# Graph attention: norm split over two engines at its start, half of its end norms taken earlier, and the next stage's key products moved into its end

## The diff under test

At the start, VectorE norms five tiles and ScalarE three, as soon as scale and shift are there; GpSimd's two subtractions for the low weight parts wait for VectorE's five tiles; the constants of GpSimd come first, and its layer biases, in fewer wide copies, move into the third unit of the first chunk. TensorE turns the rows before the product of the last bias with the output weights. At the end, the first chunk's rows get their first norm, residual and the statistics of the second norm after VectorE's last graph layer work of the second chunk; after the chunk only four tiles are left for those. ScalarE takes six tiles of the last norm and VectorE two. Gamma is multiplied in as the mean is taken off, and the residual is added as the row is scaled. The narrow attention's two key products are TensorE's last work of graph attention. The narrow attention makes the key parts first, and adds up the last stage's weights for their scale after the first queries' low part.

```diff
@@ -1668,12 +1673,19 @@
             steps = Tally(pool, end_steps)
             steps.add(nc.gpsimd.memset(mask[:], 0.0))
             steps.add(nc.gpsimd.memset(ident_b[:], 0.0))
-            steps.add(nc.gpsimd.memset(bias[0][:], 0.0))
-            steps.add(nc.gpsimd.memset(bias[1][:], 0.0))
+            steps.add(nc.gpsimd.memset(b_picked[:], 0.0))
             given.wait(pool)
             nc.gpsimd.tensor_copy(lin_bb[:], lin_b[:].broadcast_to([P, P])).then_inc(wide_ready, 1)
             nc.gpsimd.memset(ones[:], 1.0).then_inc(wide_ready, 1)
             steps.step(nc.gpsimd.memset(ident_two[:], 0.0))
+            nc.gpsimd.affine_select(out=mask[:], in_=mask[:], compare_op=ALU.is_ge, fill=MASKED, base=0,
+                                    pattern=[[0, 2], [-1, P]], channel_multiplier=1).then_inc(const_done, 1)
+            nc.gpsimd.affine_select(out=ident_b[:], in_=ident_b[:], compare_op=ALU.not_equal, fill=1.0, base=0,
+                                    pattern=[[-1, P]], channel_multiplier=1).then_inc(const_done, 1)
+            steps.step(nc.gpsimd.affine_select(out=ident_two[:], in_=ident_two[:], compare_op=ALU.not_equal, fill=1.0,
+                                               base=0, pattern=[[0, 2], [-1, P]], channel_multiplier=1))
+            pool.wait_ge(xh_ready, 5)
             pool.wait_ge(w_hi_ready, 2)
             nc.gpsimd.tensor_tensor(wqk_lo[:, 1, :], w_qk[:, 1, :], wqk_hi[:, 1, :], ALU.subtract)\
                 .then_inc(w_lo_ready, 1)
@@ -1681,21 +1693,19 @@
             nc.gpsimd.tensor_tensor(wv_lo[:], wv[:], wv_hi[:], ALU.subtract).then_inc(w_lo_ready, 1)
             nc.gpsimd.memset(v_hi[:, :, :, GK], 1.0).then_inc(v_ones, 1)
             nc.gpsimd.memset(v_lo[:, :, :, GK], 0.0).then_inc(v_ones, 1)
-            nc.gpsimd.affine_select(out=mask[:], in_=mask[:], compare_op=ALU.is_ge, fill=MASKED, base=0,
-                                    pattern=[[0, 2], [-1, P]], channel_multiplier=1).then_inc(const_done, 1)
-            nc.gpsimd.affine_select(out=ident_b[:], in_=ident_b[:], compare_op=ALU.not_equal, fill=1.0, base=0,
-                                    pattern=[[-1, P]], channel_multiplier=1).then_inc(const_done, 1)
-            steps.step(nc.gpsimd.affine_select(out=ident_two[:], in_=ident_two[:], compare_op=ALU.not_equal, fill=1.0,
-                                               base=0, pattern=[[0, 2], [-1, P]], channel_multiplier=1))
-
-            steps.step(nc.gpsimd.tensor_copy(b_parts[:, :, 0, :], b_g[:]))
-            steps.step(nc.gpsimd.tensor_tensor(b_parts[:, :, 1, :], b_g[:], b_parts[:, :, 0, :], ALU.subtract))
-            for l in range(2):
+            def layer_biases():
+                steps.step(nc.gpsimd.tensor_copy(b_parts[:, :, 0, :], b_g[:]))
+                steps.step(nc.gpsimd.tensor_tensor(b_parts[:, :, 1, :], b_g[:], b_parts[:, :, 0, :], ALU.subtract))
                 for i in range(4):
                     row = slice(32 * i, 32 * i + 1)
-                    nc.gpsimd.tensor_copy(bias[l][row], b_parts[row, l, i % 2, :].unsqueeze(1)
-                                          .broadcast_to([1, HALF, GK])).then_inc(bias_ready, 1)
-            pool.wait_ge(bias_ready, 8)
+                    nc.gpsimd.tensor_copy(b_picked[row], b_parts[row, :, i % 2, :]).then_inc(bias_picked, 1)
+                pool.wait_ge(bias_picked, 4)
+                for l in range(2):
+                    nc.gpsimd.tensor_copy(bias[l][:], b_picked[:, l, :].unsqueeze(1).broadcast_to([P, HALF, GK]))\
+                        .then_inc(bias_ready, 1)
...
+                    if n == 2:
+                        layer_biases()
...
+                if ch == 0 and i == 0:
+                    pe.wait_ge(bias_ready, 2)
...
             given.wait(pe)
             for c in range(GPAIRS):
-                nc.tensor.matmul(bank[c // 4][:, (c % 4) * D:(c % 4 + 1) * D], lin_t[:], wo[:, c, :], start=True,
-                                 stop=True)
+                ins = nc.tensor.matmul(bank[c // 4][:, (c % 4) * D:(c % 4 + 1) * D], lin_t[:], wo[:, c, :], start=True,
+                                       stop=True)
+            ins.then_inc(lin_psum, 1)
+            for t in range(TILES):
+                if t in (3, 4):
+                    pe.wait_ge(xh_ready, t + 1)
+                elif t < 3:
+                    pe.wait_ge(xh_ready, 4)
+                else:
+                    pe.wait_ge(xh_scalar, t - 4)
+                ins = nc.tensor.transpose(bank[4 + t // 4][:, (t % 4) * P:(t % 4 + 1) * P], xh[:, t, :], g.ident[:])
+                if t % 4 == 3:
+                    ins.then_inc(xt_psum, 1)
             pe.wait_ge(wide_ready, 2)
             for c in range(GPAIRS):
                 ins = nc.tensor.matmul(bank[2][:, 0:D], lin_bb[:], wo[:, c, :], start=(c == 0), stop=(c == GPAIRS - 1))
             ins.then_inc(lin_psum, 1)
-            pe.wait_ge(xh_ready, 1)
-            transpose_rows(nc, pe, xh, None, g.ident[:], bank[4:6], xt_psum)
...
-            pe.wait_ge(bias_ready, 8)
             chunk(0)
             chunk(1)
+            g.narrow.wait(pe)
+            pe.wait_ge(drained, 48)
+            for half in range(2):
+                ins = nc.tensor.matmul(bank[4 + half], g.narrow.w[:, 1, :], g.ct[:, half * BANK:(half + 1) * BANK],
+                                       start=True, stop=True)
+            ins.then_inc(keys_done, 1)
...
             given.wait(act)
             nc.scalar.activation(wqk_hi[:, 0, :], w_qk[:, 0, :], ACT.Copy, scale=GK ** -0.5).then_inc(w_hi_ready, 1)
+            nc.scalar.copy(wqk_hi[:, 1, :], w_qk[:, 1, :]).then_inc(w_hi_ready, 1)
             norm_root(nc, act, nb, 1)
-            nc.scalar.copy(wqk_hi[:, 1, :], w_qk[:, 1, :]).then_inc(w_hi_ready, 1)
             nc.scalar.copy(wv_hi[:], wv[:]).then_inc(w_hi_ready, 1)
-            act.wait_ge(lin_psum, 1)
-            nc.scalar.copy(halves(lin_wo[:].rearrange("p c n -> p (c n)")), two_banks[0]).then_inc(lin_ready, 1)
-            nc.scalar.copy(const_rows[:], bank[2][:, 0:D]).then_inc(lin_ready, 1)
+            act.wait_ge(nb.scale_ready, 1)
+            for t in SCALAR_TILES:
+                nc.scalar.activation(xh[:, t, :], g.x[:, t, :], ACT.Identity, bias=nb.shift[:, t:t + 1],
+                                     scale=nb.rstd[:, t:t + 1]).then_inc(xh_scalar, 1)
             for j in range(2):
                 act.wait_ge(xt_psum, j + 1)
                 nc.scalar.activation(x_hi[:, j * BANK:(j + 1) * BANK], bank[4 + j], ACT.Copy, scale=gamma_in[:, 0:1])\
                     .then_inc(x_hi_ready, 1)
+            act.wait_ge(lin_psum, 1)
+            nc.scalar.copy(halves(lin_wo[:].rearrange("p c n -> p (c n)")), two_banks[0]).then_inc(lin_ready, 1)
+            act.wait_ge(lin_psum, 2)
+            nc.scalar.copy(const_rows[:], bank[2][:, 0:D]).then_inc(lin_ready, 1)
...
+            def half_root(k, ch):
+                some = slice(GT * ch, GT * ch + GT)
+                act.wait_ge(nb.var_ready, k)
+                nc.scalar.activation(nb.sd[:, some], nb.ve[:, some], ACT.Sqrt).then_inc(nb.sd_ready, 1)
+            def end_apply(k, tiles):
+                act.wait_ge(nb.scale_ready, k)
+                for t in tiles:
+                    nc.scalar.activation(g.x[:, t, :], xh[:, t, :], ACT.Identity, bias=nb.shift[:, t:t + 1],
+                                         scale=nb.rstd[:, t:t + 1])
...
+                else:
+                    half_root(2, 0)
...
-            norm_root(nc, act, nb, 2)
-            norm_finish(nc, act, nb, 3, xh, g.x)
+            half_root(3, 0)
+            half_root(4, 1)
+            end_apply(2, end_tiles(0))
+            half_root(5, 1)
+            end_apply(3, LAST_SCALAR)
...
-            norm_apply(nc, ends, nb, g.x, xh)
-            nc.vector.memset(diag[:], 0.0).then_inc(xh_ready, 1)
+            for t in VECTOR_TILES:
+                nc.vector.tensor_scalar(xh[:, t, :], g.x[:, t, :], nb.rstd[:, t:t + 1], nb.shift[:, t:t + 1], ALU.mult,
+                                        ALU.add).then_inc(xh_ready, 1)
+            ends.add(nc.vector.memset(diag[:], 0.0))
...
+            def end_stats(ch):
+                for t in end_tiles(ch):
+                    ends.add(nc.vector.bn_stats(nb.stats[:, t, :], xh[:, t, :]))
+                ends.settle()
+                for t in end_tiles(ch):
+                    ends.add(nc.vector.bn_aggr(nb.mv[:, t, :], nb.stats[:, t, :]))
+                ends.settle()
+                some = slice(GT * ch, GT * ch + GT)
+                nc.vector.tensor_scalar(nb.ve[:, some], nb.mv[:, some, 1], EPS, None, ALU.add).then_inc(nb.var_ready, 1)
+            def end_centre(ch):
+                for t in end_tiles(ch):
+                    ends.add(nc.vector.scalar_tensor_tensor(xh[:, t, :], y[:, t, :], nb.mv[:, t, 0:1], gamma_out[:],
+                                                            ALU.subtract, ALU.mult))
+            def inverse_root(k, ch):
+                some = slice(GT * ch, GT * ch + GT)
```

(82 more changed lines are left out.)

## The program it belongs to

```python
def _L1_attn_ref(x, gamma_in, Wq, Wk, Wv, gnn_w, gnn_b, lin_w, lin_b, Wo, gamma_out):
    ...
    xn = layer_norm(x, gamma_in)
    q = (xn @ Wq).reshape(b, n, HEADS, DHEAD).transpose(0, 2, 1, 3) * scale
    k = (xn @ Wk).reshape(b, n, HEADS, DHEAD).transpose(0, 2, 1, 3)
    v = (xn @ Wv).reshape(b, n, HEADS, DHEAD).transpose(0, 2, 1, 3)
    sim = jnp.einsum('bhid,bhjd->bhij', q, k)
    ...
    attn = jax.nn.softmax(sim.astype(jnp.float32), axis=-1)
    out = jnp.einsum('bhij,bhjd->bhid', attn, v)
    ...
    for l in range(GNN_DEPTH):
        h = feats @ gnn_w[l] + gnn_b[l]
        h = jnp.einsum('bij,bjd->bid', adj, h) / deg
        feats = jax.nn.gelu(h + feats, approximate=False)
    gnn_out = feats @ lin_w + lin_b
    out = out + gnn_out.reshape(b, HEADS, n, DHEAD)
    out = out.transpose(0, 2, 1, 3).reshape(b, n, HEADS * DHEAD)
    return layer_norm(out @ Wo, gamma_out)

def _L1_xattn_ref(q, k, v, Wq, bq, Wk, bk, Wv, bv, Wo, bo):
    query = _split_heads(q @ Wq + bq)
    key_ = _split_heads(k @ Wk + bk)
    value = _split_heads(v @ Wv + bv)
    ...
```

## Where the time went without the edit

| what | before |
| --- | --- |
| median of 3 runs (range) | 808.38 us (806.09 to 809.15) |
| the profiled execution: its own time, span | 810.03 us, 808.3 us |
| granted TensorE clock, mean of the span | 0.887 |
| busy: TensorE matmul, VectorE, ScalarE, GpSimd | 655.8, 572.3, 475.9, 361.2 us |
| graph attention's first instruction | 375.67 us |
| ScalarE at its start: root done, value weights rounded | 378.48, 380.36 us |
| GpSimd's copies of the layer biases | 387.30 to 392.56 us |
| second chunk, VectorE's last graph layer work ends | 650.49 us |
| second chunk, ScalarE's last two copies start; Gelu between them | 652.02, 656.05 us; 652.93 to 653.99 us |
| end, VectorE: statistics, means and variances (twice) | 1.65 and 0.64 us for eight tiles |
| end, VectorE: first norm, gamma, residual, five tiles of last norm | 2.14, 1.23, 1.22, 1.38 us |
| narrow attention: five steps from the values' bias to the rounded weights | 681.59 to 686.25 us |

### Profiler output for the unedited kernel

The page is one execution under the profiler, slowest core; times in us unless marked ns, Lnnn a source line. Parts: engine busy times, 40 slices in busy tenths (PEclk is TensorE's granted clock), DMA queues, the critical chain, the costliest instruction groups (busy, mean ns, idle before and its releaser), DMA issues. The chain is left out here.

```text
span 808.3 us, 19871 instructions
## 1 busy us (share of the span) xinstructions
PE 655.8 (81%) x8112; PEld 475.1 (59%) x8112; DVE 572.3 (71%) x1240; ACT 475.9 (59%) x746; POOL 361.2 (45%) x344
## 2 busy tenths in 40 slices
PE   6997789999999786874689798979978954999463
PEld 2333367778777675544367698847777942455232
DVE  4897578767786575367679769359977747688587
ACT  4563567777786532783479652558846333366466
POOL 6498377667765440443659700038840001455100
PEclk9799599999999976996789799989999996599767
DMA  7454500000000000000000000000000003300000
GB/s 245 159 208 144 162 2 3 2 3 3 2 4 3 2 1 1 1 2 0 1 2 2 2 1 3 2 1 2 2 2 2 2 1 100 109 2 1 1 0 27
DMA packets 19770, 24.50 MB, mean 30 GB/s; under 512 B 4488, under 2 KB 15952, under 8 KB 19680
## 3 DMA queue, kind: packets, MB, share of 16 engines
q1 hardware_dynamic: 19248, 23.23, 8.9%
q10 hardware_dynamic: 432, 0.01, 0.0%
HBM read 20.54 MB, written 2.69 MB: 29 GB/s over the span
## 5 line engine op out<-in xcount | busy, mean ns | idle before, releaser
L678 POOL TENSOR_TENSOR probs_lo<-probs,probs_hi 128x768 f16<-128x768 f32 x64 | 105.0, 1643 | 60.6 <-ACT probs L872 55.4
L929 DVE TENSOR_REDUCE max_cols<-banks 128x2 f16<-128x768 f32 x64 | 61.5, 962 | 20.4 <-PE banks L759 20.2
L871 ACT ACTIVATE probs_hi<-banks 128x768 f16<-128x768 f32 x64 | 51.8, 810 | 25.5 <-PE banks L781 25.1
L872 ACT ACTIVATE probs<-banks 128x768 f32<-128x768 f32 x64 | 51.5, 805 | 0.0
L2566 ACT ACTIVATE n_probs<-banks 128x1024 f32<-128x1024 f32 x32 | 32.7, 1023 | 31.4 <-PE banks L2492 31.3
L2427 POOL TENSOR_TENSOR n_max_diag<-n_identity_h,n_max_cols 128x512 f16<-128x512 f16 x32 | 33.3, 1039 | 39.6 <-DVE n_max_cols L2628 32.8
L1711 POOL TENSOR_TENSOR g_diag_products<-g_probs,identity_two 128x512 f32<-128x512 f32 x32 | 40.7, 1271 | 21.1 <-ACT g_probs L2025 13.0
L2628 DVE TENSOR_REDUCE n_max_cols<-banks 128x2 f32<-128x512 f32 x64 | 41.0, 683 | 10.8 <-PE banks L2468 10.6
L1704 POOL TENSOR_TENSOR g_values_lo<-g_values,g_values_hi 128x512 f16<-128x512 f32 x16 | 18.0, 1124 | 68.1 <-DVE g_values L2139 68.1
L800 PE MATMUL banks<-values_hi,probs_hi 128*128 128x65 f16 x384 | 41.8, 194 | 6.7 <-DVE out_normal L946 3.8
L1820 PE MATMUL banks<-g_values_hi,g_probs_cols_hi 128*128 128x65 f16 (+1 forms) x384 | 41.8, 199 | 2.8 <-DVE g_probs_cols_lo L2150 2.2
(11 more groups left out here) (531 smaller groups left out, 2321.7 us busy)
## 6 DMA issues: line engine op xcount, KB each, us to landing
c_wide<-ssm_c_rows SPq DMA_DIRECT2D x8, 512.0 KB, 4.0
abs_z<-ssm_c_rows SPq DMA_DIRECT2D x4, 512.0 KB, 3.8
soft_tail<-ssm_c_rows SPq DMA_DIRECT2D x4, 512.0 KB, 3.8
w_all<-in_L_ffn_w_dram SPq DMA_DIRECT2D x2, 512.0 KB
narrow_parts<-nk_parts SPq DMA_DIRECT2D x6, 128.0 KB, 3.1
narrow_parts<-nq_parts SPq DMA_DIRECT2D x6, 128.0 KB, 2.4
nk_terms<-narrow_parts SPq DMA_DIRECT2D x2, 384.0 KB, 3.6
nq_terms<-narrow_parts SPq DMA_DIRECT2D x2, 384.0 KB, 4.4
```

The lines of the kernel that those rows point to most:

```text
L678: nc.gpsimd.tensor_tensor(flat(e_lo[n % 3][:]), flat(e[n % 2][:]), flat(e_hi[n % 3][:]), ALU.subtract)\
L871: nc.scalar.activation(e_hi[n % 3][:], banks_of(("unit", n))[:, :, 0:KEYS], ACT.Exp, scale=DK ** -0.5)
L872: nc.scalar.activation(e[n % 2][:], banks_of(("unit", n))[:, :, 0:KEYS], ACT.Exp, scale=DK ** -0.5)\
L929: nc.vector.tensor_reduce(max_col[n % 2][:].rearrange("p (h n) -> p h n", h=2)[:, :, 0], row_banks[:, :, 0:KEYS], AX.X, ALU.max, negate=Tr ...
```

## Expected

In three serial stretches one engine's ordered list was taken to set the end. Savings of 4 + 5.5 + 1.7 = 11.2 us, less about 1 for the biases, gave 798 us, 8 in 10 between 794 and 802.5.

## On the chip

The kernel now needs 1.7% less time.

The changed kernel takes 793.11 us (median of 4 runs, 792.16 to 794.62), the kernel before, run beside it, 807.24 us (4 runs, 805.89 to 809.15). The ratio is 0.9833, 95% interval 0.9801 to 0.9865, so 13.5 us less (10.9 to 16.1), worked out from 807.24; the two medians themselves lie 14.1 us apart. The profiled execution of the changed kernel took 794.62 us, its span is 792.9 us, its mean granted clock 0.897.

The account below looks back on a forecast made before the run.

Parts of the forecast that it names:

- the start: Graph attention's start: norm shared with ScalarE, GpSimd's subtraction held back; projections begin near 385 us instead of 389.00, about 4 us saved.
- the end: Last row addition to next stage's first turn, 13.8 us on VectorE alone: about 8.3 us expected, 5.5 us saved.
- the narrow attention's beginning: Key products leave the queries' path, queries' parts go out about 2 us earlier; 1.7 us saved before the first maxima.
- the layer biases: GpSimd's biases inside the first chunk: some 3 us, mostly absorbed by its idle time; about 1 us lost.
- the first chunk's share: End norm work done early for the first chunk: some 6.5 us, fitting VectorE's 8.71 us of idle time.
- The table load: Load for the root on ScalarE, behind a Gelu and before its last copy: said to just fit; no size given.
- VectorE's rounding of the weights: Narrow attention's beginning: rounding on VectorE then holds the first maxima, at 686.62 us before; 1.7 us counted.
- The strongest way to the other side: Graph attention's 297 us at mean TensorE clock 0.85 instead of 0.887: 13 us cost, 811 us; slower by over 0.5%: 0.02.
- The collision at the start: Start norms: one VectorE tile took 2,759 ns against a median of 382, about as long as GpSimd's 2.24 us subtraction beside it.

## Looking back

### Why the prediction was wrong

**The main cause.** The change is faster because three serial stretches of graph attention and its border became shorter, and each does so by itself. Counted in the traces, from graph attention's first product to its first scores 17.1 us became 11.4; from the last row addition to the next stage's first turn 13.8 became 8.2; from that turn to the narrow attention's first maxima 13.6 became 12.2. Built alone into the kernel before, the new start saved 5.2 us (ratio 0.9935, interval 0.9910 to 0.9960), the new end 6.1 us (0.9924, 0.9891 to 0.9957) and the earlier key products 3.1 us (0.9962, 0.9943 to 0.9981). That is 14.4 us together, against 13.5 us (10.9 to 16.1) for the whole change: the parts add up, as they should where they follow one another on one path.

**The direction and the three places were right, the size was too small.** The prediction took 4 us for the start, 5.5 for the end and 1.7 for the narrow attention's beginning, and gave 1 us back for the layer biases. It said 798 us (794 to 802.5); 793.11 was measured.

**The start: the term that was mis-sized.** The prediction put the first products of queries and keys near 385 us instead of 389.00, and they came at 384.96. But it put nothing down for the work behind them: it let that work take as long as in the trace of before. There the granted clock was 0.50, after two waits of 3.6 and 1.6 us, and the stretch to the first scores took 3.80 us; after the change it ran at 1.00 and took 2.31. So the start was worth 5.8 us in the traces and not 4. That the pace belongs to what TensorE did before, and not to the place in the program, was shown by itself: in the old order, with both waits filled by products that nobody reads, the stretch took 2.32 us at the full clock. The Trainium skill, TensorE: Matmul & The Clock Gate, section "What's actually happening", says that the array's clock is gated by how busy TensorE has lately been; the rows agree, with 8.12 of 13.30 us busy before the slow stretch and 11.68 of 12.71 before the fast one. A wait by itself does not decide it: with the whole change and only the last bias's product back before the turns, TensorE waited 1.79 us ahead of the same products, and they ran at the full clock. Traces of three kernels with the old start all have the half clock there, and those of two with the new start the full clock.

Whether these 1.5 us reach the end of the program is not shown by a time. The start alone saved 5.2 us, and its interval (3.2 to 7.3) holds 4 as well as 5.8. The kernel with both waits filled was 0.6 us faster, with an interval from 2.2 us faster to 1.0 slower, and in its profiled execution a later wait for weights was 2.3 us longer (3.32 against 1.03).

**The biases: a cost that did not come.** The prediction took off 1 us for GpSimd's biases inside the first chunk. They took 3.4 us there, out of a wait of GpSimd's that was 4.02 us before and 0.68 behind them. From the first scores to that chunk's row addition the kernels with the biases there took 132.5 to 133.9 us, those with the biases in their old place 132.7 to 134.2. No cost can be seen; GpSimd's idle time took it.

The prediction counted this move only as a cost, and the rows show more. In the kernel before TensorE does not open the first chunk until all eight bias copies are done; they ended at 392.56 us, and the first scores came at 392.82. With the end norms alone changed, the first scores waited 0.47 us for these copies. With the copies in their old place the first scores could hardly have come earlier, however early the rows were ready. This is argued from the rows; no run has the new start with the old copies.

**The end: right.** 5.5 us forecast, 5.6 in the trace of the change and 5.7 in that of the end alone. The claim that the first chunk's share fits VectorE's idle time held, but with less room than counted: it put the share at 6.5 us, and the wait of 8.71 us before the last row addition shrank to 0.78, so the share took 7.9, of which VectorE waited 2.61 for ScalarE's root. The table load of 1.28 us, put between the last Gelu and ScalarE's last copy, left that copy still waiting 0.54 us for TensorE. The second chunk was 1.1 us longer after the change, but 1.0 us longer with the start alone too, which has none of the inserted work, and as short as before, 132.2 us, in the kernel with the bias product back before the turns, which has it: no sign of a cost of the inserted work.

**The narrow attention's beginning: right.** 1.7 us forecast, 1.4 in the trace of the change, 1.85 in that of the key products alone. As forecast, VectorE's rounding of the weights ends last there: the first maxima follow it without a wait. The time of the key products alone, 3.1 us less (1.5 to 4.6), is larger: its interval holds 1.7 and 1.85, and 1.4 lies just outside it. Whether this part also shortens the 32 units behind it is open; the one trace has them at 62.9 us, the longest of all, but it is of the slowest of that kernel's ten executions (808.57 us against a median of 803.99).

**What is left.** Counted in the traces, the start (1.8 us) and the biases (1 us) make 2.8 of the 4.9 us between forecast and time; the end and the narrow attention together take 0.2 off that. The forecast began at 808.38 us; run beside the change the kernel before was at 807.24, and in 23 later runs at 806.58, so at least a further 1.1 us is the starting point. The rest, some 1.2 us, lies inside the scatter: the 32 units of the narrow attention alone took 58.9 to 62.9 us in the traces of eight kernels, and their length goes with the granted clock of that stretch (62.85 us at 0.84, 58.90 at 0.90). In the two profiled executions they ran at 0.85 before and 0.89 after, which is part of why the spans differ by 15.4 us, more than the times do.

**The strongest way to the other side** was a lower clock under a denser schedule, a mean of 0.85 over graph attention. It did not come: over graph attention the mean was 0.90 before and 0.91 after. The 0.887 that the prediction set beside it is the mean of the whole span.

**The collision at the start was there, but read from the wrong pair.** The prediction set VectorE's tile of 2,759 ns beside a GpSimd subtraction of 2.24 us. In the trace two of the eight tiles were long: one of 2.16 us beside that subtraction, and the one of 2,759 ns beside the second subtraction, which began 0.04 us ahead of it and took 2.11. With both held until VectorE's five tiles were done, none took over 345 ns. The Trainium skill, SBUF — State Buffer, section "Who interferes with whom", says that some VectorE instructions and GpSimd's share a port pair that one of them holds for a whole instruction while the other stands still; the trace agrees. The first subtraction itself became slower, 2.99 us; it now begins beside a VectorE operation that reads two tiles.

Most of the earlier rows seem to come from holding GpSimd back, not from the split. After the change VectorE begins a tile every 0.26 us; at that pace all eight would have been ready near 381.3 us, against 380.8 with ScalarE's three and 385.2 before. This is an estimate from the rows; no run has the one without the other.

### To carry to other kernels

When waits in front of a burst of TensorE work are removed, look up the granted clock of that burst before taking over its old length: 3.80 us at 0.50 became 2.31 at 1.00. Work on an earlier chunk is well put into the wait for the last one, if it is no longer than the wait, its own waits counted in: 8.71 us of wait took half of the end's norms, with 0.78 us to spare, and cost the chunk nothing visible. Before reading a gain from two traces, compare the stretches that no part of the change touches, and their granted clock; here they moved by 1 to 4 us by themselves, the 32 units of the narrow attention from 62.85 us at 0.84 to 58.90 at 0.90.

### What the runs showed of the hardware that was not expected

A wait of 1.79 us between the turns and the products of queries and keys was followed by the half clock in the old order with ten products that nobody reads before the turns, and by the full clock in the kernel with the whole change but the bias product before the turns. In both the eight turns before it ran at the full clock (1.09 and 1.04 us). In the first kernel TensorE had also waited 1.39 us just before those turns; in the second it had worked without a wait since graph attention's first product. In the changed kernel the turns came behind 3.75 us of work and a wait of 0.66 us, and ran at half clock (1.97 us). With the bias product in front of the turns the first scores came 0.7 us earlier than in the changed kernel, though TensorE then waits behind the turns.

The same instructions do not get the same clock in every execution. The turns of the kernel before took 1.97 us behind a wait of 3.60 us; with the end norms alone changed, which leaves the start as it was, they took 1.13 us behind a wait of 4.11 us. So a reading of the clock from one trace is one sample. In the 32 units of the narrow attention length times granted clock was 52.6 to 53.4 us in the traces of all eight kernels, and TensorE was busy for 95% of that stretch (58.95 of 61.88 us before): there the clock accounts for the scatter.
